# An eighth embedding table read by one-hot products in a DLRM tower, with later weight loads and splits

## The diff under test

Table 2 (1250 rows, ten chunks) moves from the gathered to the one-hot tables. GpSimd issues 72 gathers instead of 76, and the groups of transposes have 4, 4, 4, 3, 2 and 1 tables instead of 4, 4, 4, 4, 2 and 1. The loads of the first layer's weights and of the dense rows start when the last table has arrived; before, they were issued right behind it. Weights 0 to 3 were split in and behind the last two one-hot steps; now 0 to 4 are split beside the first tile's four spans of dots and 5 and 6 behind its split. The places of the weights in the shared memory and those of a few transposes change with this.

```diff
--- before.py
+++ after.py
@@ -32,7 +32,7 @@
 HALF = H1 // 2
 ROWS = [125000, 1000, 1250, 1250, 1250, 1250, 12500, 1000, 12500, 12500, 12500, 12500, 1000,
         1250, 1250, 12500, 12500, 1000, 1000, 12500, 1250, 1250, 1000, 1000, 1250, 1250]
-ONE_HOT = [1, 7, 12, 17, 18, 22, 23]
+ONE_HOT = [1, 7, 12, 17, 18, 22, 23, 2]
 GATHERED = [f for f in range(FEATURES) if f not in ONE_HOT]
 ORDER = GATHERED + ONE_HOT + [DENSE]
 N_HOT, N_GATHERED = len(ONE_HOT), len(GATHERED)
@@ -46,7 +46,7 @@
 BANK = 512
 
 
-GROUPS = [(0, 4), (4, 8), (8, 12), (12, 16), (16, 18), (18, N_GATHERED)]
+GROUPS = [(0, 4), (4, 8), (8, 12), (12, 15), (15, 17), (17, N_GATHERED)]
 BANK_GROUPS = 4
 SPAN_BANKS = 2
 SPAN_ROWS = BANK_GROUPS * SPAN_BANKS
@@ -62,9 +62,8 @@
 X_ROWS = SPARE - 1
 
 
-W_PLACES = [4, 5, 6, 2, 3, 0, 1]
+W_PLACES = [5, 6, 0, 1, 2, 3, 4]
 L1_PARTS = [(0, 1), (1, 3), (3, 5), (5, QCOLS)]
-W_EARLY = 4
 
 
 def first_col(q):
@@ -113,27 +112,22 @@
 
         if i == 3:
             steps.append(("x_slot", 0))
-        if i >= N_HOT - 2:
-            n = (i - N_HOT + 2) * W_EARLY // 2
-            steps.extend(("weights_hi", c) for c in range(n, n + W_EARLY // 2))
         steps.append(("hot_slot", i))
         take(1 if i >= 1 else 0)
     take(1)
     steps.append(("pads", 0))
-    steps.extend(("weights_lo", c) for c in range(W_EARLY))
-    dots(0, [weights(4), ["take"] + weights(5), weights(6), []])
+    dots(0, [weights(0) + weights(1), ["take"] + weights(2), weights(3), weights(4)])
+    steps.extend(weights(5) + weights(6))
     take(1)
     steps.extend([("layer1", 0, 0), ("layer1", 0, 1)])
     take(1)
     steps.extend([("layer1", 0, 2), ("layer1", 0, 3)])
-    dots(1, [[("turn", 0)], [], ["take"], []])
+    dots(1, [[("turn", 0)], ["take"], ["take"], []])
     steps.append(("layer2", 0))
     take(1)
     steps.extend([("layer1", 1, 0), ("layer1", 1, 1)])
     take(1)
-    steps.append(("layer1", 1, 2))
-    take(2)
-    steps.append(("layer1", 1, 3))
+    steps.extend([("layer1", 1, 2), ("layer1", 1, 3)])
     dots(2, [[("turn", 1)], [], ["take"], []])
     steps.append(("layer2", 1))
     take(1)
@@ -317,13 +311,14 @@
                 for c in chunks:
                     sp.dma_start(w1_raw[:, W_PLACES[c], :], w_pairs[:, c * H1:(c + 1) * H1]).then_inc(w1_in[c], 16)
 
-            load_weights([0, 1, 2])
+            sp.wait_ge(table_in[(N_HOT - 1) % TABLE_RING], 32 * ((N_HOT - 1) // TABLE_RING + 1))
+            load_weights([0, 1])
             for q in range(QUADS):
                 sp.dma_start(pairs[(q + 1) * QUAD - SPARE:(q + 1) * QUAD], x_rows[q]).then_inc(x_rows_in, 16)
             sp.wait_ge(table_lo_done, tables_split(N_HOT - 1))
-            load_weights([3, 4])
+            load_weights([2, 3])
             sp.wait_ge(table_lo_done, tables_split(N_HOT))
-            load_weights([5, 6])
+            load_weights([4, 5, 6])
             sp.dma_start(w2_sb[:], w2.rearrange("(c p) n -> p c n", p=P)).then_inc(w2_in, 16)
             sp.dma_start(b2_b[:], b2.partition_broadcast(P).rearrange("p o n -> p (o n)")).then_inc(b2_in, 16)
             sp.dma_start(w3_b[:], w3.partition_broadcast(P).rearrange("p o n -> p (o n)")).then_inc(w3_in, 16)
```

## The program it belongs to

```python
F, D, B = 26, 128, 512                # tables: 9 of 12500 rows or more, 17 of 1000 or 1250
e = stack([tbl_f[ids[:, f]] for f in range(26)], axis=1)          # [512, 26, 128]
combined = concatenate([e, dense_x[:, None, :]], axis=1)          # [512, 27, 128]
z = einsum('bfd,bgd->bfg', combined, combined)[:, triu_i, triu_j] # [512, 351]
h = maximum(concatenate([z, dense_x], 1) @ W_top1 + b_top1, 0)    # [479, 512]
h = maximum(h @ W_top2 + b_top2, 0)                               # [512, 256]
y = h @ W_top3                                                    # [256, 1]
```

## Where the time went without the edit

| | before |
|---|---|
| time, median of 3 (lowest, highest) | 130.95 us (130.82, 132.6) |
| the profiled execution | 131.49 us, span 129.7 us |
| busy: TensorE, VectorE, ScalarE, GpSimd | 107.3, 73.5, 75.4, 80.9 us |
| last gather on the chain of waits | lands 104.97 to 107.45 us |
| one-hot products end, first dots start | 47.3 us, 50.65 us |
| granted TensorE clock, 30 to 40, 40 to 50, 50 to 60, 60 to 70 us | 0.96, 0.70, 1.00, 0.83 |
| DMA share in the same four | 0.97, 0.79, 0.21, 0.20 |

### Its profile

The page is one execution under the profiler, slowest core; times in us unless marked ns, Lnnn a source line. Parts: engine busy times, 40 slices in busy tenths (PEclk is TensorE's granted clock), DMA queues, the critical chain, the costliest instruction groups (busy, mean ns, idle before and its releaser), DMA issues.

```text
span 129.7 us, 1943 instructions
## 1 busy us (share of the span) xinstructions
PE 107.3 (83%) x626; PEld 90.5 (70%) x626; DVE 73.5 (57%) x223; ACT 75.4 (58%) x208; POOL 80.9 (62%) x83
## 2 busy tenths in 40 slices
PE   4929989988936975965499999989999569998992
PEld 4827766866815755964378997869997347996970
DVE  5384999797619512589800797503987002888222
ACT  4253579799356807799712599435896132887110
POOL 3877878788778877778777877778777750000000
PEclk9986999999995589999779999999999999999999
DMA  3999767677998963211121212212122120000000
GB/s 56 202 263 234 212 148 198 160 163 187 337 139 168 272 213 93 71 46 51 51 61 40 61 47 54 58 48 61 40 63 54 49 66 0 0 0 0 5 0 1
DMA packets 6598, 12.87 MB, mean 99 GB/s; under 512 B 1802, under 2 KB 3449, under 8 KB 6564
## 3 DMA queue, kind: packets, MB, share of 16 engines
q1 hardware_dynamic: 4156, 7.76, 23.4%
q0 software_dynamic: 2432, 4.99, 16.4%
HBM read 12.74 MB, written 0.00 MB: 98 GB/s over the span
## 4 chain that ended last, share of the span: by engine, by line
POOL 60%; issue 18%; PE 12%; DMA 3%; DVE 3%; POOLq 1%; ACT 1%
POOL gathered L353 60%; PE dot_span L612 5%; DVE pairs L287 2%; DMA gathered<-tbl,idx 2%; DMA idx<-ids 1%; PE ht_bank L670 1%; POOLq L157 1%; PE h_bank L552 1%; PE h_bank L556 1%; PE slot_bank L556 1%; PE slot_bank L552 1%; PE slot_bank L553 1%; PE h_bank L553 1%; ACT pairs L422 0%; PE ht_bank L665 0%
## 5 line engine op out<-in xcount | busy, mean ns | idle before, releaser
L353 POOL DMA_INDIRECT gathered<-tbl,idx x76 | 80.1, 1055 | 24.2 <-issue 22.9
L287 DVE COPY pairs<-dot_span 26x56 f32<-26x56 f32 x128 | 26.5, 207 | 20.1 <-PE dot_span L612 18.4
L612 PE MATMUL dot_span<-combined_t 128*128 128x104 f32 x256 | 30.7, 275 | 2.3 <-DVE pairs L287 1.2
L612 PEld LDWEIGHTS dot_span<-combined_t 128*128 128x128 f32 x256 | 29.6, 192 | 3.4 <-DVE pairs L287 1.5
L422 ACT ACTIVATE pairs<-dot_span 26x56 f32<-26x56 f32 x128 | 26.8, 209 | 8.5 <-PE dot_span L612 7.0
L478 DVE TENSOR_SCALAR one_hot<-hot_ids_b,row_numbers 125x512 fp32r<-125x512 int16 x49 | 20.3, 485 | 2.2 <-DMA hot_ids_b<-hot_ids 2.2
L415 ACT ACTIVATE combined_t<-slot_bank 128x512 f32<-128x512 f32 (+2 forms) x24 | 12.3, 530 | 11.1 <-PE slot_bank L591 10.7
L576 PE MATMUL h_bank<-one_hot,table_hi 125*128 125x512 f32 x32 | 15.4, 483 | 3.3 <-DVE table_lo L462 2.6
L591 PE MATMUL slot_bank<-ident,gathered 128*128 128x128 f32 x76 | 12.2, 280 | 4.3 <-DMA gathered<-tbl,idx 3.8
L552 PE MATMUL h_bank<-w_hi,pairs_hi 128*128 128x512 f32 (+1 forms) x28 | 11.7, 416 | 4.4 <-ACT pairs_hi L432 4.4
L591 PEld LDWEIGHTS slot_bank<-ident,gathered 128*128 128x128 f32 x76 | 9.5, 145 | 7.4 <-issue 5.2
(11 more groups left out here) (57 smaller groups left out, 105.8 us busy)
## 6 DMA issues: line engine op xcount, KB each, us to landing
arrivals<-tbl SPq DMA_DIRECT2D x7, 448.0 KB
arrivals<-w_pairs SPq DMA_DIRECT2D x7, 256.0 KB, 11.7
gathered<-tbl,idx POOLq DMA_INDIRECT x76, 2.9
hot_ids_b<-hot_ids SPq DMA_DIRECT2D x7, 125.0 KB
w_sb<-w SPq DMA_DIRECT2D x1, 512.0 KB, 12.4
arrivals<-tbl SPq DMA_DIRECT2D x7, 52.0 KB
pairs<-x_rows SPq DMA_DIRECT2D x4, 84.0 KB
x_t<-dense_t SPq DMA_DIRECT2D x1, 256.0 KB, 7.7
```

The lines of the kernel that those rows point to most:

```text
L287: last = copy(dst, src)
L353: pool.indirect_dma_start(gathered[:, t % GATHER_RING, n, :], None, tables[GATHERED[n]], bass.IndirectOffsetOnAxis(ap=idx[:, at:at + 1], a ...
L612: last = pe.matmul(dot_spans[n % 2][:, at:at + QUADS * COLS], combined_t[:, i, k].rearrange("p j s -> p (j s)"), combined_t[:, i, k, :, 1: ...
```

## Timing with the edit

New time over old: 1.048, so slower.

| | before | changed |
|---|---|---|
| time, median of 4 (lowest, highest) | 131.03 us (130.82, 132.6) | 137.64 us (137.53, 137.85) |
| ratio to before | | 1.048, 95% interval 1.040 to 1.056 |
| span of the profiled execution | 129.7 us | 135.7 us |
| TensorE waits for gathered rows | 3.8 us, four waits | 3.8 us, one wait |

The change makes the kernel slower by 4.8%. Measured once more beside another kernel, it took 136.94 us (134.13 to 138.23) against 130.84 us for the kernel before, 1.047 by the medians: its times spread more there. Ratios with an interval leave out executions more than 1.5% above the fastest of the same kernel; of this second measurement that leaves only the 134.13 us, 1.024 of the kernel before, so the size of the loss is less certain than the interval above says.

The account below looks back on a forecast made before the run. It took GpSimd's gathers and a nearly gapless TensorE to pace the kernel. First layer 2.5 us later, less 2.7 and 0.4 at the end, less about 1 for clock and waits: -1.6 us, so 129.3 us, range 126.8 to 131.8.

Parts of the forecast that it names:

- the first layer start 2.5 us later: At the first layer: 5.7 - 4.5 + 1 + 0.3 for late rows, 2.5 us later in sum.
- rows that land late: Third batch of gathered rows of tile 1, which may land late: 0.3 us in the sum at the first layer.
- strongest case for the other side: DMA queues crowded at 38 to 54 us, first layer 5 us later, 133 us; slower by over 2% had 0.10.
- the one-hot stage end 1.2 us later: One-hot stage: about 5.7 us of added table work against 3 us of stall and 1.5 us of slow clock back.
- The new table's stage: One-hot stage: twenty products 4.4 us; nine comparisons plus the table's split about 5.7 us on VectorE, the longer.
- The stall that was to come back: One-hot stage: of TensorE's 3.22 us stall for ScalarE, some 3 us come back with the weights held back.
- The clock: After the one-hot stage's stall, granted clock 0.70 over 40 to 50 us: 1.5 us expected back.
- Splits beside the first dots: Two more weight chunks split there, on engines TensorE already waits for before the first layer: 1 us more.
- The gain at the end: Near the end: 2.7 us of gather waits and 0.4 us of transposes vanish; about 1 us for clock and waits.

## Review

### Why the prediction was wrong

The prediction was 129.3 us, a little faster; the changed kernel took 137.64 us, 4.8% slower.

**Main cause.** The loads of weights and dense rows, held back until the last table has arrived, leave as one burst at 42.9 us. The DMA engines are full from 45 to 61 us, and gathered rows issued at 44.62 us land 12.76 us later. TensorE transposes these rows, of tile 1's third group, in front of tile 0's first dots. It waits 3.8 us, and then runs two spans of dots in 5.80 us instead of 3.79 at a lower clock: 5.8 us together. From the last one-hot product to the end of these two spans it took 10.96 us, in the kernel before 6.95 us: 4.0 us more. With only that group of transposes moved behind the second span, the kernel took 130.77 us, 0.987 of the kernel before on the same chip (0.974 to 0.999), where the changed kernel stands at 1.048. The Trainium skill says (DMA: Bandwidth & Descriptors, Issuing engines are not separate DMA queues) that transfers started by different engines run on the same 16 DMA engines and interleave. By that rule gathers issued by GpSimd get no lane of their own beside SyncE's loads, and the trace agrees: the median from issue to landing was 2.9 us in the kernel before and 4.1 us in the changed one, and 12.76 us for the rows in question. Late rows were there before too (11.1 us at the longest), but TensorE stood only 0.97 us for them ahead of the first dots.

**The steps that failed.** The prediction had the first layer start 2.5 us later; it started 9.8 us later (73.24 against 63.48 us). Two terms of its sum failed. It put 0.3 us for rows that land late, and they cost 4.0 us with the slow clock behind them. It had named the mechanism, and in its strongest case for the other side priced the kernel at 133 us; what it did not do was ask how long rows take when every load starts at once. And it had the one-hot stage end 1.2 us later, 5.7 us for the table less 4.5 us of stall and slow clock that were to come back; it ended 5.8 us later (53.07 against 47.32 us). The two are linked, as the table also delays the burst. With seven tables and the loads held back the burst began at 35.45 us and the first dots at 52.11 us; with eight, at 42.89 and 58.39 us.

**The new table's stage** was put at 5.7 us. Its products took 5.2 us on TensorE (47.86 to 53.07 us), so the work was priced well. The stage is more than its work: with only the table added, the one-hot stage ended 8.0 us later (55.31 against 47.32 us), because TensorE's stalls in front of a table's last comparison grew from 4.2 to 7.2 us in all, the longest 4.81 us for the eighth table's load. The sum had no term for that.

**The stall that was to come back** was put at 3 us, and 1.5 us more for the clock behind it, on the belief that the weights beside the last table caused it. With seven tables this was nearly right: with the loads held back the one-hot stage ended 4.2 us earlier (43.14 against 47.32 us). With eight it ended 2.2 us earlier than with the table alone (53.07 against 55.31 us), and in four other profiles with the same one-hot stage 1.7 to 4.8 us earlier. The last table needed 9.2 us from issue to use before (27.78 to 36.99 us) and 7.5 us with the loads held back and seven tables; the eighth table needed 10.1 us with the loads beside it and 7.8 us with them held back (35.13 to 42.89 us). So the hold saves 1.7 to 2.3 us of landing, but a load of nearly 8 us still doesn't fit in the time that it has, as only two tables are held at once. The stalls in front of a table's last comparison, from the fourth table on, were 5.5 us in the changed kernel (2.38, 0.38, 0.26, 2.52). Some of this differs from run to run: the 2.38 us was 0.6 to 1.7 us in five other profiles with eight tables.

**The clock.** The products behind the long stall ran slowly for 2.7 us (46.13 to 48.86) instead of 5.9 us (39.91 to 45.84), a gain of about 1.6 us at half speed; the 1.5 us predicted was right, but the slow first dots (2.0 us) took it away again. (It is a part of the stage's 2.2 and 4.2 us, not on top of them.)

**Splits beside the first dots** were put at 1 us. They cost nothing that can be told from the spread: from the transposes behind the second span to the first layer it is 9.21 us in both kernels, 9.1 us with the table added and the splits left where they were, and 8.9 to 10.1 us in three further profiles with the splits beside the dots and that group in front.

**The gain at the end** was put at 4.1 us (2.7 us of waits for gathers, 0.4 us of transposes, 1 us of clock and other waits) and was 3.8 us. The waits for the last gathers did vanish. This term was right, and it can be had only once. With only the loads held back and the splits moved (seven tables) the first layer came 3.6 us late and the end 2.0 us; with only the table added, 5.9 us and 2.2 us; with both, 9.8 us and 6.0 us. At the first layer the halves add up (9.5 of 9.8 us, with a one-hot stage that varies by 3 us from profile to profile). At the end each alone was paid partly out of the same slack of TensorE, 1.6 and 3.7 us of it, while both together got 3.8 us back. That is why 1.1% and 2.2% make 4.8%.

What stays open: the size of the clock's share in the time. With TensorE kept busy through the wait the first dots ran at full speed, and the kernel took 135.92 us against 136.94 us beside it, a difference within the spread of the runs. It is open too what in the burst holds the rows up. The loads issued behind the first layer's weights do not (14.8 us from the burst's start to the use of the rows without them, 14.6 us with them), but the weights and the dense rows were not tried apart, nor spread over time, and the 91 GB/s at which the full DMA engines ran from 49 to 53 us have no explanation here.

### What to carry to other kernels

Holding loads back does not make them cheaper; it moves them onto whatever is in flight when they are let go. Before doing so, ask which small transfer is due in that stretch, and whether an engine that runs its work in a fixed order needs it before work that could go ahead: moving that one step took no extra work and here brought the kernel from 1.048 to 0.987 of the kernel before. By the traces 3 to 5 us of that are the step; the rest is the spread of the one-hot stage. And slack at the end of a kernel pays for one delay, so the prices of two changes measured alone don't add up.

### What the hardware showed that was not expected

- From the first held-back load to the use of the rows it took 14.6 us in the changed kernel and 15.6 us in its second profile, 14.8 us with 0.75 MB of later loads taken out from behind the weights, 16.0 us with the rows transposed behind the second span, at most 14.2 us with TensorE kept busy, and 15.8 us with seven tables, where the burst began 7.4 us earlier (35.45 against 42.89 us). The late rows follow the start of the burst, and what was issued behind the weights made no difference that can be told from the spread.
- Behind an idle stretch of 3.8 us the first dots ran at the lower clock. The mean granted clock was 0.79 from 53 to 58 us and 0.50 from 58 to 61 us, and 32 products took 5.80 us instead of 3.79; with 30 transposes in that stretch they took 3.72 us. The Trainium skill (TensorE: Matmul & The Clock Gate, What's actually happening) gives 1.2 and 2.4 GHz as the only two states, the lower one after idling; the products of the one-hot stage agree with it, one each 0.43 us behind the stall at 46 us, and one each 0.23 us from 49 us on.
